# Three dense expert mixtures: order of expert 0's first layer, the turned routing weights and the second biases

## The chip, the cores and the metric

One core of one Trainium2 chip runs the whole program in one launch. Its engines run side by side, each with its own queue in program order, and wait for one another on semaphores: TensorE (PE in the profile) multiplies matrices into PSUM, eight banks of 128 partitions by 512 words; VectorE (DVE) and ScalarE (ACT) work element by element and empty PSUM; GpSimd (POOL) is idle here; SyncE (SP) issues the transfers. The metric is the device time of one execution in microseconds (us).

## What is computed

The program is a Perceiver-like network of twelve layers, each added to x, which holds 512 tokens of 256 features. Four of the layers are mixtures of eight experts. Cut to one token t, the three that the change touches compute

```
moe0  (top 2 of 8, plus one shared expert with weight 1)
      p = softmax(t @ gate_w + gate_b);  c[e] = p[e] if e is among the two largest, else 0
      a, b = split(t @ w1[e] + b1[e]);   y[e] = (silu(a) * b) @ w2[e] + b2[e]
moe1  (top 2 of 8, weights renormalised, no biases)
      y[e] = (silu(t @ gate[e]) * (t @ up[e])) @ down[e]
moe2  (top 1 of 8)
      y[e] = gelu(t @ w1[e] + b1[e]) @ w2[e] + b2[e]
all   x = x + sum over e of c[e] * y[e]
```

The hidden widths are 256 (moe0), 512 (moe1) and 1024 (moe2). In the program every expert sees every token, and c[e] is zero where an expert wasn't chosen: that is what dense means here. The second biases need no expert's result: their part of the sum is `c @ b2`, called the base below.

## The kernel before

The stages run one after another; each waits for the count of stages that are done (`stage_done`). A class `Moe` writes one dense mixture as one function for each engine; its objects are moe0 (9 experts, the first one shared; `nh` = 2 hidden blocks of 128, `glu`), moe1 (8 experts, `nh` = 4, `glu`, no second biases) and moe2 (8 experts, `nh` = 8, no `glu`). A fourth mixture, `Capped`, is a class of its own.

Ahead of a mixture stands a layer norm, which leaves the turned tokens in `hT`. Products are made from split numbers: ScalarE copies a value rounded to a shorter form (high part), VectorE subtracts it from the value (low part), and TensorE multiplies high by high, high by low and low by high. So each product of the experts is three matmuls for each of two halves of the features. x is split first (`x_split`), then expert 0's first and second weights (`act_weights`, `dve_weights`: `w1_split`, `w2_split`); later experts' weights are split while the expert ahead of them runs.

The order of the work is written out by hand, engine by engine:

- TensorE (`pe`, from line 328): the logits, into bank 0; wait for the routing weights `cw` (`cw_ready`); turn them by four transposes into bank 1; wait for VectorE's copy of them, `cwT`; multiply `cwT` by the second biases into banks 6 and 7; wait until VectorE has added these to x (`shifted`). For moe1, without second biases, it waits for `cw_ready` alone. Then the loop over experts: the first layer in blocks of 128 hidden columns (line 366), each into its banks (two banks out of 0 to 3 for `glu`, else one), followed by the second layer into banks 4 to 7 (line 376). A block waits until the block that used its bank has become hidden values: two blocks back with `glu`, four without. An expert's first block is so ahead of its first hidden value by `depth` = 2 or 4 blocks.
- ScalarE (`act`): the high parts of x and of expert 0's weights, the exponential of the logits (in moe1 a second one, after both choices), then for each block the activation (line 415).
- VectorE (`dve`): the low parts, the routing in some twenty small steps on 32 numbers for each partition (lines 442 to 482), the copy of `cwT` (line 486), the addition of the base to x (line 489), and then the loop over experts: for each block the bias and product (line 504 or 508, `glu` only), the high part (511) and the low part (513) of the hidden values; the next expert's weights (394, 397); and x plus `c[e]` times y (518).
- SyncE (`sp`): each expert's weights, two experts ahead, released by the splits of the expert that held the buffer.

Line numbers are those of the kernel before, as in the profile.

Of the kernel before, what the change touches and what calls it, by code (L numbers as in the profile page):

```python
# [17 lines left out]
ALU = mybir.AluOpType  # L18
# [4 lines left out]
P = 128  # L23
B, S, D = 8, 64, 256
N = B * S
T = N // P
# [9 lines left out]
E = 8  # L36
# [29 lines left out]
def program(nc, A, out):  # L66
    with ExitStack() as ctx:
# [10 lines left out]
        x = sb("x", [P, T, D])  # L78
# [33 lines left out]
        ps = ctx.enter_context(nc.psum_tensor("ps", [P, 8, CHUNK], F32))  # L112
# [35 lines left out]
        ident = const("ident")  # L148
        one_row = ones[0:1, :]

        def bank(i, w=CHUNK, p=P):
            return ps[0:p, i, 0:w]
# [71 lines left out]
        def own(v):  # L224

            return v.bitcast(F32)
# [45 lines left out]
        class Moe:  # L272
# [55 lines left out]

            def pe(self, pe, s):
                pe.wait_ge(stage_done, s)  # L330
                for t in range(T):
                    o = ps[:, 0, t * E:(t + 1) * E]
                    if self.rbias:
                        pe.matmul(o, one_row, row(self.rbias), start=True, stop=False)
                    for k in range(K2):
                        ins = pe.matmul(o, hT[:, k, t * P:(t + 1) * P], routers[:, self.router, k, :],
                                        start=(k == 0 and not self.rbias), stop=(k == K2 - 1))
                ins.then_inc(self.logits_ready, 1)
                nE = self.experts
                if self.b2 is not None:  # L340
                    pe.wait_ge(self.cw_ready, self.o + 1)
                    for t in range(T):
                        ins = pe.transpose(ps[0:nE, 1, t * P:(t + 1) * P], self.cw[:, 0:nE, t], ident)
                    ins.then_inc(self.cwT_psum, 1)
                    pe.wait_ge(self.cwT_ready, self.tables + 1)
                if self.b2 is not None:
                    for t in range(T):
                        ins = pe.matmul(ps[:, 6 + t // 2, (t % 2) * D:(t % 2 + 1) * D],
                                        self.cwT[0:nE, t * P:(t + 1) * P], self.b2[:, :], start=True, stop=True)
                    ins.then_inc(self.base_psum, 1)  # L350
                    pe.wait_ge(self.shifted, 2 * self.o + 2)
                else:
                    pe.wait_ge(self.cw_ready, self.o + 1)

                pe.wait_ge(self.x_split, self.o + 1)
                for e in range(self.experts):
# [4 lines left out]
                    for j in range(nh):  # L361
# [6 lines left out]
                        ins.then_inc(hid_psum, 1)  # L368
                    pe.wait_ge(self.w2_split, self.m0 + e + 1)
# [62 lines left out]

            def dve(self, dve, s):
# [7 lines left out]
                logits = ps[:, 0, 0:T * E].rearrange("p (t e) -> p t e", t=T)  # L441
# [41 lines left out]
                nE = self.experts  # L483
                if self.b2 is not None:
                    dve.wait_ge(self.cwT_psum, self.turns + 1)
                    dve.tensor_copy(self.cwT[0:nE, :], bank(1, N, nE)).then_inc(self.cwT_ready, 1)
                if self.b2 is not None:
                    dve.wait_ge(self.base_psum, self.tables + 1)
                    dve.tensor_tensor(x[:, :, :].rearrange("p t d -> p (t d)"),
                                      ps[:, 6:8, :].rearrange("p a b -> p (a b)"),  # L490
                                      x[:, :, :].rearrange("p t d -> p (t d)"), ALU.add)
                    dve.drain().then_inc(self.shifted, 1)
                flat = self.cw.rearrange("p e t -> p (e t)")

                for e in range(self.experts):
                    c, h, g, loads = self.counts(e)
                    for j in range(self.nh):
# [15 lines left out]
                        dve.tensor_tensor(low, full, own(high), ALU.subtract).then_inc(hid_ready, 1)  # L513
                    if e + 1 < self.experts:
                        self.dve_weights(dve, e + 1)
# [2213 lines left out]
```

## Time and profile before

| | |
|---|---|
| median of 3 runs | 2802.33 us (2801.17 to 2802.48) |
| profiled execution | 2802.26 us, of which its span 2800.4 us |
| busy in the span | TensorE 89%, VectorE 58%, ScalarE 42%, GpSimd 11% |
| mean granted clock of TensorE | 0.939 of full speed |
| stretch of moe0, moe1, moe2 up to the end of expert 0's second layer | about 1000 to 1031, 1218 to 1256, 1910 to 1951 us |

The span runs from the first to the last instruction of one profiled execution. A timeline lists an engine's instructions in order of time, like ones merged into a row: start, length, engine, line, operation, what is written and read, how many, and in brackets how long the engine was idle before and what released it. A released "DVEq" is an instruction of VectorE's queue that isn't counted as work, such as a drain that raises a semaphore. Matmul records of float32 come two for each matmul. TensorE's clock has two levels, 1.2 and 2.4 GHz; the granted clock of a window is its mean in parts of 2.4 GHz, so 0.50 is the lower level throughout.

### The profile page before, as it was taken

The page shows a single profiled execution, that of the slowest core. Times are in us where ns is not written, and L with a number is a line of the kernel's source. Part 1 is how long each engine was busy: PE and PEld are TensorE (multiplying, and loading weights), DVE is VectorE, ACT ScalarE, POOL GpSimd, SP SyncE. Part 2 cuts the span into 40 slices and gives each one's busy share as a digit, 9 for nine tenths or more (in the row PEclk, how much of TensorE's full clock was granted, in tenths as well). Part 3 has the DMA queues.
Part 4 walks back from the last instruction along what each step waited for, and adds up shares of the span by engine and source line. Part 5 has one row for each costly group of instructions (what it writes and reads, how often), then busy time and mean ns, then how long its engine had stood idle before and what let it go on. Part 6 is the DMA issues. An engine that isn't in the chain of part 4 may idle for free.

```text
span 2800.4 us, 47631 instructions
## 1 busy us (share of the span) xinstructions
PE 2503.0 (89%) x19582; PEld 1895.0 (68%) x19582; DVE 1614.0 (58%) x3283; ACT 1171.8 (42%) x1943; POOL 296.6 (11%) x265
## 2 busy tenths in 40 slices
PE   6999999789888877869889999978997999999768
PEld 4788888545445466558678888856995777777435
DVE  6665664263463446457677777655665666666342
ACT  3333333123233222332256666633443666666421
POOL 1221111000000000110221111010003111111000
PEclk9999999989899889979999999988998999999779
DMA  3000000101001011022010100011211010000232
GB/s 123 24 24 24 24 24 31 67 16 51 22 30 52 0 57 46 24 92 101 29 47 26 48 26 25 2 61 61 91 46 48 25 49 25 25 25 2 66 123 98
DMA packets 74637, 124.74 MB, mean 45 GB/s; under 512 B 5652, under 2 KB 56118, under 8 KB 74423
## 3 DMA queue, kind: packets, MB, share of 16 engines
q1 hardware_dynamic: 74424, 121.69, 12.7%
q8 instruction: 159, 2.61, 0.4%
q14 instruction: 54, 0.44, 0.0%
HBM read 121.16 MB, written 0.52 MB: 43 GB/s over the span
## 4 chain that ended last, share of the span: by engine, by line
PE 61%; issue 16%; DVE 14%; ACT 4%; DVEq 3%; POOL 1%; DMA 1%; POOLq 0%; SPq 0%; ACTq 0%
PE ps L1369 7%; PE ps L870 7%; PE ps L1346 5%; PE ps L888 5%; PE ps L855 4%; PE ps L813 3%; PE ps L856 3%; PE ps L243 2%; PE ps L839 2%; PE ps L251 2%; PE ps L1740 2%; PE ps L366 2%; PE ps L830 1%; PE ps L1357 1%; DVE w L1145 1%
## 5 line engine op out<-in xcount | busy, mean ns | idle before, releaser
L870 PE MATMUL ps<-consts,w 128*128 128x128 f32 (+1 forms) x1664 | 279.3, 281 | 29.8 <-ACT w L1074 14.9
L1137 DVE TENSOR_REDUCE scratch<-ps 128x1 f32<-128x512 f32 (+1 forms) x512 | 261.9, 567 | 41.9 <-PE ps L856 39.1
L1074 ACT ACTIVATE w<-ps 128x512 f32<-128x512 f32 x256 | 153.0, 598 | 274.4 <-PE ps L870 274.4
L1079 ACT ACTIVATE w<-ps,scratch 128x512 f32<-128x512 f32 (+1 forms) x384 | 256.2, 704 | 24.8 <-DVE scratch L1139 18.4
L1145 DVE COPY w<-ps 128x512 f32<-128x512 f32 (+1 forms) x256 | 125.0, 488 | 229.9 <-PE ps L870 229.2
L366 PE MATMUL ps<-rounded 128*128 128x512 f32 x984 | 236.2, 398 | 18.2 <-DVEq L482 14.1
L870 PEld LDWEIGHTS ps<-consts,w 128*128 128x128 f32 (+1 forms) x1664 | 195.3, 140 | 78.1 <-issue 36.6
L366 PEld LDWEIGHTS ps<-rounded 128*128 128x128 f32 x984 | 186.3, 192 | 61.7 <-DVEq L482 14.2
L1369 PE MATMUL ps<-scratch 128*128 128x256 f32 (+2 forms) x896 | 205.4, 383 | 0.0
L855 PE MATMUL ps<-rounded,hT_rounded 128*128 128x512 f32 (+1 forms) x512 | 201.8, 394 | 2.9 <-POOL rounded L1001 2.4
L813 PE MATMUL ps<-rounded 128*128 128x512 f32 (+1 forms) x768 | 190.0, 386 | 10.6 <-DVE rounded L1116 10.6
L1346 PE MATMUL ps<-rounded,wp_rounded 128*128 128x512 f32 (+1 forms) x768 | 187.5, 380 | 2.5 <-ACT scratch L1467 1.4
L1369 PEld LDWEIGHTS ps<-scratch 128*128 128x128 f32 (+2 forms) x896 | 165.0, 190 | 30.4 <-issue 10.6
L376 PE MATMUL ps<-rounded 128*128 128x256 f32 x1368 | 171.0, 284 | 11.5 <-DVE rounded L513 8.3
L888 PE MATMUL ps<-w,scratch 128*32 128x64 f32 (+1 forms) x6656 | 178.0, 224 | 2.4
L376 PEld LDWEIGHTS ps<-rounded 128*128 128x128 f32 x1368 | 167.2, 192 | 18.1 <-DVE rounded L513 10.1
L856 PE MATMUL ps<-rounded 128*128 128x512 f32 (+1 forms) x512 | 171.1, 367 | 0.0
L813 PEld LDWEIGHTS ps<-rounded 128*128 128x128 f32 x768 | 130.4, 196 | 34.6 <-issue 15.1
L888 PEld LDWEIGHTS ps<-w,scratch 128*32 128x32 f32 (+1 forms) x6656 | 116.5, 110 | 50.9 <-DVE w L1145 22.6
L1346 PEld LDWEIGHTS ps<-rounded,wp_rounded 128*128 128x128 f32 x768 | 126.7, 191 | 31.3 <-issue 9.9
L1458 ACT ACTIVATE scratch<-ps 128x512 f32<-128x512 f32 x64 | 38.2, 597 | 199.9 <-PE ps L1357 199.9
L415 ACT ACTIVATE hn<-ps,cols 128x512 f32<-128x512 f32 x82 | 56.4, 689 | 155.4 <-PE ps L366 153.5
(365 smaller groups left out, 4222.7 us busy)
## 6 DMA issues: line engine op xcount, KB each, us to landing
scratch<-in_ctxT SPq DMA_DIRECT2D x32, 801.0 KB, 5.7
w<-in_w_l SPq DMA_DIRECT2D x16, 1024.0 KB, 7.6
scratch<-in_ctx SPq DMA_DIRECT2D x24, 512.0 KB, 5.2
w<-in_w_l SPq DMA_DIRECT2D x16, 512.0 KB, 4.4
w<-in_w_l SPq DMA_DIRECT2D x27, 256.0 KB, 3.0
scratch<-in_w_l SPq DMA_DIRECT2D x6, 1024.0 KB, 13.1
w<-in_fc_w SPq DMA_DIRECT2D x8, 512.0 KB, 4.6
w<-in_mproj_w SPq DMA_DIRECT2D x4, 1024.0 KB, 7.6
```

The costliest lines, as they stand in the source:

```text
L366: ins = pe.matmul(bank(bk), w[ii][:, k, m * P:(m + 1) * P], self.hT[jj][:, k, :], start=(n == 0 and k == 0), stop=(n == 2 and k == K2 - 1))
L376: ins = pe.matmul(bank(4 + t, D), self.hid[ii][:, m, t * P:(t + 1) * P], w2[jj][:, m, :], start=(m == 0 and n == 0), stop=(m == nh - 1 and ...
L813: ins = pe.matmul(bank(into, w), self.w[i][:, k, m * P:(m + 1) * P], self.xT[x_][:, k, a:a + w], start=(n == 0 and k == 0), stop=(n == 2 a ...
L855: pe.matmul(bank(c, w), self.q_all[:, quad, at:at + 2 * S], keys, start=True, stop=False)
L856: pe.matmul(bank(c, w), self.q_low[:, quad, at:at + 2 * S], keys, start=False, stop=True)\
L870: ins = pe.transpose(ps[0:n, 4, i * P:(i + 1) * P], self.p[J % 2][:, kt * P:kt * P + n], ident)
L888: ins = pe.matmul(ps[at:at + 32, 6, j * S:(j + 1) * S], v[0:n, self.v_at(kt, h):self.v_at(kt, h) + 32], pT[0:n, kt, hh * S:(hh + 1) * S], ...
L1079: act.activation(self.p[J % 2][:, a:z], ps[:, 0:4, :].rearrange("p a b -> p (a b)")[:, a:z], ACT.Exp, bias=self.st[:, J % 2:J % 2 + 1]).th ...
L1137: dve.tensor_reduce(part[:, c:c + 1], bank(c, self.WIDTHS[c]), AX.X, ALU.max)
L1145: dve.tensor_copy(o, i).then_inc(self.pT_dve, 1)
L1346: ins = pe.matmul(bank(c, w), self.q[b % 2][i][:, k, 2 * j * S:(2 * j + 2) * S], self.xT[b % 2][x_][:, k, a:a + w], start=(n == 0 and k == 0),
L1369: ins = pe.matmul(bank(6, D), self.pT[0:n, kt, :], self.m[b % 3][0:n, kt, :], start=(kt == 0), stop=(kt == KT))
```

## The change

In the three dense mixtures TensorE begins expert 0's first layer straight behind the logits, as soon as x and the first weights are split. After `depth` blocks of it (both blocks of moe0, two of moe1's four, four of moe2's eight) come the transposes of `cw` and the multiplication with the second biases, now a function `pe_base`. The waits for the routing weights and for the addition to x stand ahead of expert 0's second layer. On VectorE a function `dve_base` puts the copy of `cwT` behind the hidden values of block 0, and the addition of the base to x behind those of the last of these blocks. The logits move from bank 0 to bank 4 and the turned weights from bank 1 to bank 5, since banks 0 to 3 now take the first layer. ScalarE's and SyncE's code stays as it was.

```diff
+            def pe_base(self, pe):
+                if self.b2 is None:
+                    return
+                nE = self.experts
+                pe.wait_ge(self.cw_ready, self.o + 1)
+                for t in range(T):
+                    ins = pe.transpose(ps[0:nE, 5, t * P:(t + 1) * P], self.cw[:, 0:nE, t], ident)
+                ins.then_inc(self.cwT_psum, 1)
+                pe.wait_ge(self.cwT_ready, self.tables + 1)
+                for t in range(T):
+                    ins = pe.matmul(ps[:, 6 + t // 2, (t % 2) * D:(t % 2 + 1) * D],
+                                    self.cwT[0:nE, t * P:(t + 1) * P], self.b2[:, :], start=True, stop=True)
+                ins.then_inc(self.base_psum, 1)
+
             def pe(self, pe, s):
                 pe.wait_ge(stage_done, s)
                 for t in range(T):
-                    o = ps[:, 0, t * E:(t + 1) * E]
+                    o = ps[:, 4, t * E:(t + 1) * E]
...
                 ins.then_inc(self.logits_ready, 1)
-                nE = self.experts
-                if self.b2 is not None:
-                    pe.wait_ge(self.cw_ready, self.o + 1)
-                    for t in range(T):
-                        ins = pe.transpose(ps[0:nE, 1, t * P:(t + 1) * P], self.cw[:, 0:nE, t], ident)
...
-                    pe.wait_ge(self.shifted, 2 * self.o + 2)
-                else:
-                    pe.wait_ge(self.cw_ready, self.o + 1)
-
                 pe.wait_ge(self.x_split, self.o + 1)
                 for e in range(self.experts):
...
                         ins.then_inc(hid_psum, 1)
+                        if e == 0 and j == depth - 1:
+                            self.pe_base(pe)
+                    if e == 0:
+                        pe.wait_ge(self.cw_ready, self.o + 1)
+                        pe.wait_ge(self.shifted, 2 * self.o + 2)
                     pe.wait_ge(self.w2_split, self.m0 + e + 1)
...
+            def dve_base(self, dve, j):
+                nE, depth = self.experts, 2 if self.glu else 4
+                if j == 0:
+                    dve.wait_ge(self.cwT_psum, self.turns + 1)
+                    dve.tensor_copy(self.cwT[0:nE, :], bank(5, N, nE)).then_inc(self.cwT_ready, 1)
+                if j == depth - 1:
+                    dve.wait_ge(self.base_psum, self.tables + 1)
+                    dve.tensor_tensor(x[:, :, :].rearrange("p t d -> p (t d)"),
+                                      ps[:, 6:8, :].rearrange("p a b -> p (a b)"),
+                                      x[:, :, :].rearrange("p t d -> p (t d)"), ALU.add)
+                    dve.drain().then_inc(self.shifted, 1)
...
                 dve.drain().then_inc(self.cw_ready, 1)
-                nE = self.experts
-                if self.b2 is not None:
-                    dve.wait_ge(self.cwT_psum, self.turns + 1)
-                    dve.tensor_copy(self.cwT[0:nE, :], bank(1, N, nE)).then_inc(self.cwT_ready, 1)
...
                         dve.tensor_tensor(low, full, own(high), ALU.subtract).then_inc(hid_ready, 1)
+                        if e == 0 and self.b2 is not None:
+                            self.dve_base(dve, j)
```

## Rows read from the trace of the kernel before

**Rows 1.** The page, part 4: share of the chain that ended last, by engine.

```profile
PE 61%; issue 16%; DVE 14%; ACT 4%; DVEq 3%; POOL 1%; DMA 1%; POOLq 0%; SPq 0%; ACTq 0%
```

**Rows 2.** Timeline of TensorE, moe0: start us, us, what, count [idle before, releaser].

```profile
1011.20 1.03 PE L343 MATMUL ps<-consts,scratch 128*9 128x128 f32 x4 [5.36 <-DVEq L482]
1013.00 3.78 PE L348 MATMUL ps<-b_l,scratch 9*128 9x256 f32 x8 [0.77 <-DVE scratch L486]
1018.12 7.63 PE L366 MATMUL ps<-rounded 128*128 128x512 f32 x24 [1.35 <-DVEq L492]
1027.24 1.67 PE L376 MATMUL ps<-rounded 128*128 128x256 f32 x12 [1.48 <-issue]
...
1030.65 5.63 PE L366 MATMUL ps<-rounded 128*128 128x512 f32 x24
```

**Rows 3.** Timeline of VectorE, moe0.

```profile
1005.88 0.19 DVE L442 TENSOR_REDUCE scratch<-ps 128x4 f32<-128x32 f32 x1 [1.85 <-PE ps L336]
...
1012.27 0.68 DVE L486 COPY scratch<-ps 9x512 f32<-9x512 f32 x1 [1.15 <-PE ps L343]
1016.82 1.22 DVE L489 TENSOR_TENSOR x<-ps,x 128x1024 f32<-128x1024 f32 x1 [3.87 <-PE ps L348]
1025.11 0.75 DVE L504 SCALAR_TENSOR_TENSOR x<-ps,cols,hn 128x512 f32<-128x512 f32 x1 [7.07 <-ACT hn L415]
...
1026.45 0.69 DVE L513 TENSOR_TENSOR rounded<-x,rounded 128x512 fp32r<-128x512 f32 x1
```

**Rows 4.** Timeline of ScalarE, moe0: expert 0's first activation.

```profile
1023.09 1.28 ACT L415 ACT_TABLE_LOAD   x1 [16.49 <-PE ps L366]
```

**Rows 5.** Timeline of TensorE, moe1.

```profile
1235.88 7.91 PE L366 MATMUL ps<-rounded 128*128 128x512 f32 x24 [14.09 <-DVEq L482]
1245.10 5.73 PE L366 MATMUL ps<-rounded 128*128 128x512 f32 x24 [1.30 <-DVE rounded L513]
```

**Rows 6.** Timeline of VectorE, moe1: expert 0's first weights, low part.

```profile
1225.93 2.29 DVE L394 TENSOR_TENSOR rounded<-w,rounded 128x2048 fp32r<-128x2048 f32 x1 [5.31 <-ACT rounded L386]
```

**Rows 7.** Timeline of ScalarE, moe1.

```profile
1234.25 0.20 ACT L408 ACTIVATE scratch<-scratch 128x4 f32<-128x4 f32 x1 [4.26 <-DVEq L470]
1241.16 1.28 ACT L415 ACT_TABLE_LOAD   x1 [6.71 <-PE ps L366]
```

**Rows 8.** Timeline of TensorE, moe2.

```profile
1914.79 1.02 PE L336 MATMUL ps<-routers,hT 128*128 128x8 f32 x4
1920.31 1.02 PE L343 MATMUL ps<-consts,scratch 128*8 128x128 f32 x4 [4.50 <-DVEq L482]
...
1927.22 12.50 PE L366 MATMUL ps<-rounded 128*128 128x512 f32 x48 [1.35 <-DVEq L492]
1939.56 11.68 PE L376 MATMUL ps<-rounded 128*128 128x256 f32 x96
```

**Rows 9.** Timeline of VectorE, moe2: expert 0's first weights, low part.

```profile
1912.76 2.29 DVE L394 TENSOR_TENSOR rounded<-w,rounded 128x2048 fp32r<-128x2048 f32 x1 [0.51 <-ACT rounded L386]
```

**Rows 10.** Timeline of TensorE, the fourth mixture (Capped), which the change leaves alone.

```profile
2705.01 8.77 PE L2040 MATMUL ps<-hT,w 128*128 128x512 f32 x16
2713.61 1.04 PE L2119 MATMUL ps<-consts,scratch 128*8 128x128 f32 x8
...
2748.21 1.99 PE L2157 MATMUL ps<-b_l,scratch 9*128 9x256 f32 x8
```

**Rows 11.** Windows (us): busy time of each engine, granted clock (PEclk, 1.00 is 2.4 GHz), DMA.

```profile
core 0: us, PE busy (x) PEld busy (x) DVE busy (x) ACT busy (x) POOL busy (x), PEclk, DMA share, GB/s
992.00:993.00 1.00, 0.13 (x1) 0.00 (x0) 0.80 (x3) 0.00 (x0) 0.00 (x0) 1.00 0.00 0
994.00:995.00 1.00, 0.00 (x0) 0.00 (x0) 0.88 (x4) 0.00 (x0) 0.00 (x0) 0.93 0.90 321
1022.00:1023.00 1.00, 1.00 (x5) 0.77 (x5) 0.00 (x0) 0.00 (x0) 0.00 (x0) 0.92 0.00 0
1026.00:1028.00 2.00, 0.76 (x6) 0.79 (x7) 1.85 (x4) 2.00 (x3) 0.00 (x0) 1.00 0.00 0
2708.00:2709.00 1.00, 1.00 (x3) 0.34 (x3) 0.70 (x5) 0.34 (x1) 0.00 (x0) 0.82 0.00 0
```

More of the change, by code:

```diff
@@ L338, in pe @@
                 ins.then_inc(self.logits_ready, 1)
-                nE = self.experts
-                if self.b2 is not None:
-                    pe.wait_ge(self.cw_ready, self.o + 1)
-                    for t in range(T):
-                        ins = pe.transpose(ps[0:nE, 1, t * P:(t + 1) * P], self.cw[:, 0:nE, t], ident)
-                    ins.then_inc(self.cwT_psum, 1)
-                    pe.wait_ge(self.cwT_ready, self.tables + 1)
-                if self.b2 is not None:
[L347 to L350, printed above, removed]
-                    pe.wait_ge(self.shifted, 2 * self.o + 2)
-                else:
-                    pe.wait_ge(self.cw_ready, self.o + 1)
                 pe.wait_ge(self.x_split, self.o + 1)
@@ L440, in dve @@
                 dve.wait_ge(self.logits_ready, self.o + 1)
-                logits = ps[:, 0, 0:T * E].rearrange("p (t e) -> p t e", t=T)
+                logits = ps[:, 4, 0:T * E].rearrange("p (t e) -> p t e", t=T)
                 dve.tensor_reduce(self.mx, logits, AX.X, ALU.max)
@@ L482, in dve @@
                 dve.drain().then_inc(self.cw_ready, 1)
-                nE = self.experts
-                if self.b2 is not None:
-                    dve.wait_ge(self.cwT_psum, self.turns + 1)
-                    dve.tensor_copy(self.cwT[0:nE, :], bank(1, N, nE)).then_inc(self.cwT_ready, 1)
[L487 to L492, printed above, removed]
                 flat = self.cw.rearrange("p e t -> p (e t)")
```

## The prediction

> **What bounds the kernel now.** I read the page first: on the chain that ended last TensorE holds 61% and VectorE 14% [rows 1], so most of the kernel is matmul time, and what can be gained lies where TensorE stands still on that chain. Then I read the timeline of each engine over the start of each of the three dense mixtures, because the change touches nothing else.
>
> In the first mixture (moe0) TensorE ends the logits at about 1005.8 us, when VectorE's first routing step starts; VectorE had been idle 1.85 us by then, so the splits of x and of expert 0's weights, which stand ahead of that step in its queue, were done [rows 3]. From there nothing overlaps: the routing on VectorE, during which TensorE idles 5.36 us; four transposes; the copy of the turned weights; eight matmul records with the second biases; the addition to x. Expert 0's first layer starts at 1018.12 [rows 2, 3]. It needs none of these results: only the split x and the split weights. The reader is to see a serial chain of 12.3 us ahead of work that was ready.
>
> The second mixture (moe1) has no second biases. There TensorE stands still 14.09 us [rows 5]: first for expert 0's weights, whose low part VectorE makes from 1225.93 for 2.29 us, then for the routing [rows 6]. The third (moe2) looks like the first: logits end at 1915.8, first layer starts at 1927.22 [rows 8].
>
> **The change part by part.**
>
> *moe0.* The early blocks. TensorE goes from the logits into expert 0's first layer at 1005.8 in place of 1018.12. In the trace of before the first 24 matmuls take 7.63 us where a later expert's take 5.63 [rows 2]: TensorE's granted clock is at its lower level (1.2 GHz) when they start and rises at about 1022.15, 4.0 us later (mean 0.92 in that microsecond) [rows 11]. In the fourth mixture, which this change leaves alone, dense matmuls directly follow the logits at 2705.01, and the rise comes at about 2708.4, 3.3 us later (mean 0.82) [rows 10, 11]. So the logits, though TensorE records are back to back in them, leave the clock low, and the moved blocks start cold as they did. I take this stage's own durations (4.97 us until ScalarE starts on the first block, 7.63 us for both); by the fourth mixture's rise they would be some 0.4 us shorter, by moe1's 24 in 7.91 us 0.3 longer [rows 4, 5].
>
> Then, with the new order: block 0 done at 1005.8 + 4.97 = 1010.8. ScalarE's table load and activation take 2.02 us until VectorE starts [rows 3, 4], so 1012.8; VectorE's routing ended by 1011.2, when TensorE's transposes were released [rows 2], and doesn't hold it up. The hidden chain (bias and product, high part, low part) lasts 1025.11 to 1027.14, 2.03 us [rows 3]: 1014.85. TensorE has meanwhile done block 1 (1013.45) and the transposes: the fourth mixture's row has eight in 1.04 us at the full clock, so 0.5 for four, 1014.0 [rows 10]. Only now VectorE takes the added wait: the copy, 0.68 us [rows 3], 1015.55. Queued behind that wait on VectorE is the hidden chain of block 1, and the bias matmuls wait for the copy. At the full clock eight such records take 1.99 us (9 x 256 in the fourth mixture) against 3.78 here at the lower one [rows 2, 10]: 1017.6. Beside them VectorE does block 1's chain: 1017.65. The addition, 1.22 us [rows 3], ends at 1018.9, and TensorE's second layer, which waits for it, starts at 1019.0. The second layer then has both hidden blocks and runs without its present 0.2 us of wait: two times about 1.55 us, so that expert 1 starts at 1022.1. It started at 1030.65 [rows 2]. Gain **8.5 us**. Hidden at no cost are expert 1's weight splits: they follow the addition on VectorE and lie beside 3.1 us of second layer; if that cover were gone, the 1.2 us of the first split would be added. Ends: 8.2 with 24 matmuls in 7.91 us, 8.9 with the early rise.
>
> *moe1.* What releases the first layer is now the weight split at 1228.2 [rows 6] and not the routing; 24 matmuls in 7.91 us end at 1236.2. But ScalarE must first do the second exponential, at 1234.25, which waits for VectorE's two one-hots [rows 7]: its activation of block 0 is queued behind that. Block 0 is done by about 1233.4, so ScalarE's table load starts at 1234.47 in place of 1241.16 [rows 7]. From there the sequence is that of before (activation, hidden chain, then TensorE's third block, now at 1245.10 released by VectorE [rows 5]), 6.7 us earlier, and VectorE is free, since its routing ended by 1235.88 [rows 5]. The third block starts at 1238.4, after a stall of 2.2 us in place of 1.30 [rows 5]. Gain **6.7 us**. That number depends little on the clock, since block 0 has a microsecond to spare; it goes to 7.6 at most if the chain were as early as the split.
>
> *moe2.* Four blocks go ahead of the base. The weight split ends at 1915.05, just before the logits (1915.8) [rows 8, 9]. The first 24 of the 48 matmuls took 12.50 - 5.5 = 7.0 us [rows 2, 8]: end 1922.8. The routing is over by 1920.3 [rows 8]. Transposes 0.5 us with 0.1 of waking, copy 0.68 with 0.1, bias matmuls 1.99: 1926.25. Then blocks 4 to 7 at the full clock, 5.5 us, to 1931.75, when the second layer begins; it began at 1939.56 [rows 8]. The addition to x (1.22 us) and the conversions run on VectorE beside blocks 4 to 7 and cost nothing; without that cover it would be the 1.22. Gain **7.8 us**; with a late rise (24 in 7.91 us) 6.9.
>
> *What costs nothing.* The logits in bank 4 and the turned weights in bank 5 are the same instructions on other banks. SP's queue and the loads are untouched: later experts' loads are released by the same splits, earlier or at the same time as their use.
>
> *A rule weighed.* After dense work the clock lasted from 992.1 to about 994.9, 2.7 us, without a matmul (mean 0.93 in that microsecond) [rows 11]; with 0.76 us of matmuls in 2 us it stayed at its upper level [rows 11]. The new stretch in moe0 between the first and second layers is 5.5 us long, with 2.5 us of light matmuls in it; in moe2 it is 3.4 us, with the same 2.5. No row shows whether such work keeps the clock up. The Trainium skill, "TensorE: Matmul & The Clock Gate", section on psum-queue depth-cycling, says that short idles between groups of matmuls on changing banks can make the clock go down and up again. By that rule the trace agrees neither way; it is the first rival, priced from rows below.
>
> **The sum.** 8.5 + 6.7 + 7.8 = 23.0 us. The stages follow one another, each mixture's end releases the next layer norm, and so the sum reaches the end. The profiled execution took 2802.26 us, 2800.4 of it span; the median of the three runs is 2802.33, the same. 2802.3 - 23.0 = **2779.3 us**.
>
> **The rivals.**
>
> 1. *The clock falls in the new stretch.* For: it is longer than 2.7 us in moe0 and moe2. Against: it holds matmuls. Price: the work after it runs at half speed until the next rise, 3.3 to 4.0 us later. In moe0 the second layer of about 0.13 us each would take up to 0.21, 1.0 to 1.5 us lost, and some of the bias matmuls 0.9; in moe2 blocks 4 to 7 lose 1.5 to 2 us. In all 2.5 to 5 us: 2781.8 to 2784.3, about **2783**. 18%.
>
> 2. *The early work slows the routing, or is held.* VectorE's chain of some 20 small steps now runs beside dense matmuls, and ScalarE's and VectorE's in-order queues could hand the gain back. If routing took half as long again, moe0 would lose 1.1 us (2.7 more, of which VectorE has 1.6 free), moe1 the whole 3.3 and moe2 nothing: 2783.7. If the first layer waited until the routing's end (the change then doesn't do what it says), it would start at 1011.2, 1235.9 and 1920.3, that is 5.4, 7.7 and 4.5 us later than above, and 3.1 + 0 + 3.3 us would be left: **2796**. Against: the splits end ahead of the logits [rows 3, 9], and no result of the routing is read by the first layer. 7%.
>
> 3. *The clock stays low through expert 0* (slower than before). If light work between dense blocks kept TensorE at 1.2 GHz until expert 1, the dense blocks would take about twice as long: in moe0 3.4 + 3.1 + 1.8 us more (first layer, second layer, bias), against a gain of 8.5; in moe1 8.3 + 5.9 against 6.7; in moe2 9.5 + 11.7 + 1.8 against 7.8. That is 22 us slower, **2825**; it decides from the point at which the rise comes so late that more than 23 us of doubling are paid, that is about half of expert 0's matmuls. For: the clock stayed low through the present bias matmuls, and first blocks start low. Against: the two rises shown came 4.0 and 3.3 us after dense work began, the second straight behind logits [rows 10, 11]. 3%.
>
> **How the numbers follow.** Forecast 2779.3, 72%; its own ends are 2778.9 (early rise in moe0) and 2780.5 (late rise in moe0 and moe2). Every later stage that begins at the low clock starts 8 to 23 us earlier, and its rise can come sooner or later by the 0.7 us that lies between the two rises shown, at half price; over the stages that follow I allow 2 us to each side, an estimate: 2776.5 to 2782.5. With the first rival the range goes to 2784.3. It leaves out the second and third rivals and some of the tails. About 0.2% (5.6 us) can be told from no change. Faster by over 0.2%: forecast, first rival and most of the second, 94%; within 0.2%: 3%; slower: 3%.
>
> **What would show it.** In the changed kernel's trace: first-layer matmuls within 0.2 us of the logits in moe0 and moe2, near 1228.2 in moe1; VectorE's small steps beside them at their present length; eight bias records in about 2.0 us (3.8 would mean the low clock); the second layer of expert 0 at about 1019 (moe0) and 1931.8 (moe2), the third block of moe1 near 1238.4 less what was gained before it; a granted clock of 1.00 between the first and second layers. Wrong would be: first layers that wait, a granted clock of 0.50 after the bias matmuls, or another stage longer than before by more than a microsecond.

## The result, and the profile after

| | before | after |
|---|---|---|
| median, 6 runs each | 2802.40 us (2799.74 to 2804.86) | 2788.12 us (2784.58 to 2790.94) |
| ratio, 95% interval | | 0.9948 [0.9935, 0.9961] |
| the same, a second time (9 and 5 runs) | 2803.78 us | 2785.76 us, 0.9937 [0.9924, 0.9950] |
| profiled execution, and its span | 2802.26, 2800.4 us | 2784.89, 2783.1 us |

The kernel became 14.3 us faster, 18.0 in the second comparison. Forecast were 23.0, and 2788.1 lies above the range (2776.5 to 2784.3). In the profiled execution, the expert stages show all the steps of the prediction in their order, but several are longer than forecast. The timeline of TensorE after, in moe0 (columns as in [rows 2]):

```profile
1001.86 7.06 PE L365 MATMUL ps<-rounded 128*128 128x512 f32 x24
1008.75 0.60 PE L336 MATMUL ps<-consts,scratch 128*9 128x128 f32 x4
1010.96 3.19 PE L340 MATMUL ps<-b_l,scratch 9*128 9x256 f32 x8 [1.60 <-DVE scratch L441]
1015.54 4.39 PE L380 MATMUL ps<-rounded 128*128 128x256 f32 x24 [1.39 <-issue]
1019.76 5.62 PE L365 MATMUL ps<-rounded 128*128 128x512 f32 x24
```

The first layer (now line 365) starts with the end of the logits. The transposes (336) take 0.60 us, the forecast 0.5. But the bias matmuls (340) take 3.19 us, where 1.99 were forecast, and expert 1's first layer starts 4.22 us after the second layer (380) did, where 3.1 were forecast. VectorE in the same stretch:

```profile
1002.04 0.19 DVE L458 TENSOR_REDUCE scratch<-ps 128x4 f32<-128x32 f32 x1 [1.86 <-PE ps L351]
...
1008.29 0.75 DVE L510 SCALAR_TENSOR_TENSOR x<-ps,cols,hn 128x512 f32<-128x512 f32 x1 [1.01 <-ACT hn L419]
...
1010.23 0.67 DVE L441 COPY scratch<-ps 9x512 f32<-9x512 f32 x1
...
1014.18 1.22 DVE L444 TENSOR_TENSOR x<-ps,x 128x1024 f32<-128x1024 f32 x1 [1.36 <-PE ps L340]
```

The first routing step (458) shows when the logits ended; the hidden chain of block 0 starts at 1008.29, the copy (441) at 1010.23, the addition (444) at 1014.18. From the logits' end to expert 1's first layer it is now 17.72 us; it was 24.8 [rows 2, 3].

moe1, TensorE and then ScalarE:

```profile
1219.36 7.51 PE L365 MATMUL ps<-rounded 128*128 128x512 f32 x24 [5.87 <-issue]
1229.45 7.37 PE L365 MATMUL ps<-rounded 128*128 128x512 f32 x24 [2.58 <-DVE rounded L519]
```

```profile
1225.29 0.21 ACT L412 ACTIVATE scratch<-scratch 128x4 f32<-128x4 f32 x1 [4.26 <-DVEq L486]
1225.51 1.28 ACT L419 ACT_TABLE_LOAD   x1
```

The third block starts at 1229.45, released by VectorE's hidden values as before; ScalarE's table load for the first activation follows its second exponential (412) without a gap, as forecast. But blocks three and four take 7.37 us; they took 5.73 [rows 5]. moe2, TensorE:

```profile
1901.14 7.96 PE L365 MATMUL ps<-rounded 128*128 128x512 f32 x24
1908.94 0.60 PE L336 MATMUL ps<-consts,scratch 128*8 128x128 f32 x4
1910.31 1.99 PE L340 MATMUL ps<-b_l,scratch 8*128 8x256 f32 x8 [0.77 <-DVE scratch L441]
1912.23 7.35 PE L365 MATMUL ps<-rounded 128*128 128x512 f32 x24
1919.42 11.68 PE L380 MATMUL ps<-rounded 128*128 128x256 f32 x96
```

Here the bias matmuls have their 1.99 us, but blocks 4 to 7 behind them take 7.35 us in place of 5.5. What the slow stretches have in common is in the windows of the trace after (busy times, then PEclk, the granted clock):

```profile
core 0: us, PE busy (x) PEld busy (x) DVE busy (x) ACT busy (x) POOL busy (x), PEclk, DMA share, GB/s
1005.00:1008.70 3.70, 3.70 (x18) 2.99 (x17) 2.10 (x11) 1.97 (x2) 0.00 (x0) 1.00 0.00 0
1008.70:1011.00 2.30, 0.70 (x6) 0.33 (x4) 2.15 (x5) 1.99 (x3) 0.00 (x0) 1.00 0.00 0
1011.00:1015.50 4.50, 3.15 (x8) 1.99 (x8) 2.90 (x4) 0.16 (x1) 0.00 (x0) 0.57 0.00 0
1015.50:1019.70 4.20, 4.16 (x24) 4.19 (x25) 2.65 (x5) 0.00 (x0) 0.00 (x0) 0.65 0.26 76
...
1226.80:1229.40 2.60, 0.07 (x1) 0.00 (x0) 1.87 (x5) 1.08 (x2) 0.00 (x0) 1.00 0.00 0
1229.40:1236.60 7.20, 7.15 (x24) 5.77 (x25) 3.39 (x6) 0.60 (x1) 0.00 (x0) 0.76 0.01 2
1908.90:1912.20 3.30, 2.53 (x13) 1.66 (x11) 2.47 (x5) 0.69 (x1) 0.00 (x0) 1.00 0.37 129
1912.20:1919.40 7.20, 7.20 (x25) 5.78 (x25) 5.03 (x9) 2.06 (x3) 0.00 (x0) 0.76 0.00 0
```

In moe0 the clock is at 1.00 at the end of the first layer and through the transposes, then 0.57 in the stretch of the bias matmuls and 0.65 in the second layer. In moe1 it is still 1.00 while TensorE waits 2.58 us, then 0.76 in the blocks behind that wait. In moe2 it is 1.00 during the light work, 0.76 in the dense blocks after it. A mean between 0.50 and 1.00 is a stretch with both levels in it. So TensorE reached 2.4 GHz in the first dense blocks, dropped back to 1.2 GHz in or just behind the new stretch of light work and waiting, and climbed again while dense work ran.

### The profile page after: what moved, and what is told of

It is laid out like the page before. It is cut to its first block, busy times and chain, and to the rows that moved or that the text cites. A ratio compares the mean times of both kernels' runs of the same rounds, so it can differ in the third digit from the quotient of the medians.

```text
span 2783.1 us, 47631 instructions
## 1 busy us (share of the span) xinstructions
PE 2503.1 (90%) x19582; PEld 1897.5 (68%) x19582; DVE 1615.2 (58%) x3283; ACT 1172.8 (42%) x1943; POOL 297.0 (11%) x265
## 4 chain that ended last, share of the span: by engine, by line
PE 61%; issue 17%; DVE 14%; ACT 4%; DVEq 3%; POOL 1%; DMA 1%; POOLq 0%; SPq 0%; ACTq 0%
PE ps L1377 7%; PE ps L878 7%; PE ps L1354 5%; PE ps L896 5%; PE ps L863 4%; PE ps L821 4%; PE ps L864 3%; PE ps L243 2%; PE ps L847 2%; PE ps L251 2%; PE ps L1748 2%; PE ps L365 2%; PE ps L838 1%; PE ps L1365 1%; DVE w L1153 1%
## 5 line engine op out<-in xcount | busy, mean ns | idle before, releaser
L1377 PEld LDWEIGHTS ps<-scratch 128*128 128x128 f32 (+2 forms) x896 | 165.0, 190 | 30.4 <-issue 10.6
```

The costliest lines, as they stand in the source:

```text
L1377: ins = pe.matmul(bank(6, D), self.pT[0:n, kt, :], self.m[b % 3][0:n, kt, :], start=(kt == 0), stop=(kt == KT))
```

## Where the time went, stage by stage

A stage is counted from VectorE's variance step in the layer norm ahead of it (line 178) to the same step of the next norm, so that the pieces add up to the span. "Early" is all that runs ahead of moe0, "later" all behind moe0 that isn't moe1 or moe2. All in us, one trace for each row; the kernels are those of the next section.

| kernel | early | moe0 | moe1 | moe2 | three mixtures | later | span |
|---|---|---|---|---|---|---|---|
| before | 996.1 | 117.95 | 163.81 | 204.88 | 486.6 | 1317.7 | 2800.4 |
| before, second trace | 993.8 | 117.96 | 163.60 | 205.14 | 486.7 | 1317.6 | 2798.1 |
| after | 992.2 | 110.86 | 158.23 | 199.26 | 468.3 | 1322.5 | 2783.1 |
| after, second trace | 996.9 | 110.89 | 158.90 | 198.55 | 468.3 | 1322.7 | 2787.9 |
| new order in moe0 alone | 997.4 | 112.42 | 162.08 | 204.89 | 479.4 | 1318.1 | 2794.9 |
| in moe1 alone | 994.7 | 117.99 | 157.42 | 206.17 | 481.6 | 1319.3 | 2795.6 |
| in moe2 alone | 994.1 | 117.97 | 163.30 | 198.56 | 479.8 | 1321.1 | 2795.1 |
| after, long extra matmuls in the waits | 992.5 | 108.38 | 156.86 | 197.03 | 462.3 | 1321.7 | 2776.5 |
| after, short extra matmuls in the waits | 997.2 | 113.73 | 157.58 | 199.04 | 470.4 | 1312.7 | 2780.2 |
| after, bias product at expert 1 | 992.9 | 105.87 | 158.22 | 196.79 | 460.9 | 1319.6 | 2773.4 |
| that, with moe1's third block early | 991.3 | 105.91 | 153.55 | 197.23 | 456.7 | 1320.4 | 2768.4 |
| before, long extra matmuls in the waits | 992.5 | 115.19 | 160.93 | 201.36 | 477.5 | 1322.3 | 2792.3 |

The reader is to see three things. The three mixtures are 18.3 us shorter in both traces after than in both before, not 23.0. The later stages are 5.0 us longer in both traces after. And the early part, which has no mixture in it, moves between 991 and 997 us from execution to execution whatever the kernel: it makes up 2.3 of the 2.3 us between the two traces of before, and 4.7 of the 4.8 us between the two after. 18.3 less 5.0 is 13.3 us, against 14.3 and 18.0 measured. So of the 9.7 us that are missing from the forecast 4.7 are missing in the mixtures, and 5.0 were lost behind them.

## The experiments

Two theories stood against each other: A, the clock falls in the new stretches, in the same places each time; B, the slow places are chance. The runs are told in groups of what they tell apart.

**The changed kernel again.** No edit.

> The changed kernel once more, for a second trace and more times. Two theories for the 9 us that are missing from the forecast gain of 23. Theory A, clock: in the new stretches between expert 0's dense blocks TensorE falls to its lower clock; in the first trace that took 1.2 us (bias matmuls 3.19 instead of 1.99) and 1.3 us (second layer 4.39 instead of 3.1) in moe0, 1.6 us in moe1 (third and fourth block 7.37 instead of 5.73) and 1.8 us in moe2 (blocks 4 to 7 in 7.35 instead of 5.5). It expects the same places slow again, by 4 to 6 us in all, and the three mixture stages some 18 us shorter than before, not 23. Theory B, spread: those dips and the longer other stages (self1 +2.1, cross3 +2.7 us) are chance, differ from execution to execution, and go either way. It expects other places slow this time, and other stages longer or shorter by 0 to 4 us. Time 2784 to 2791 by both.

The bias matmuls took 3.18 us and the second layer 4.39 in moe0, blocks three and four 7.25 in moe1, blocks 4 to 7 7.18 in moe2: the same places, within 0.2 us. The three mixtures sum to 468.3 us in both traces. B falls for the mixtures. That the sums agree so closely is in part luck: moe1 was 0.7 us longer this time, with its first weights split 0.8 us later in the stage, and moe2 0.7 us shorter.

**The kernel before again.** No edit.

> The kernel before once more, for a second trace: how much its stages differ from execution to execution, against which the others are read. Theory A expects its three mixture stages to sum to 486.6 us as in the first trace, within 2; theory B expects them 3 to 5 us shorter or longer. Stages outside the mixtures: 2312 to 2320 us by both, as in the traces so far.

486.7 against 486.6 us, with each mixture within 0.3. So the mixtures' 18.3 us are a property of the two kernels. The stages outside them took 2311.4 us, 0.6 below what was expected. The time was 2799.9 us.

**One mixture at a time.** The new order in one object of the class, the old one in the other two. TensorE's part, with a remark for the other two kernels; VectorE's part is switched in the same way:

```diff
+                if self.o != 0:            # 1, 2 in the other two kernels
+                    if self.b2 is not None:
+                        self.pe_base(pe)
+                        pe.wait_ge(self.shifted, 2 * self.o + 2)
+                    else:
+                        pe.wait_ge(self.cw_ready, self.o + 1)
...
-                        if e == 0 and j == depth - 1:
+                        if self.o == 0 and e == 0 and j == depth - 1:
                             self.pe_base(pe)
...
```

> The new order in moe0 alone; moe1 and moe2 wait as before (logits and turned weights in the new banks). The moe0 stage should be 7 us shorter than before (6.5 to 8.5, as its clock falls), moe1 and moe2 within 2 us of before. Theory A expects the bias matmuls or the second layer of moe0 slow again. Time about 2795.

> The new order in moe1 alone. Theory A expects the moe1 stage 5 to 5.6 us shorter than before (6.7 less the fall of the clock behind the 2.6 to 2.9 us wait, blocks three and four 7.2 us), moe0 and moe2 as before within 2 us. Theory B: 4 to 7 us, as chance has it. Time about 2797.

> The new order in moe2 alone. Theory A expects the moe2 stage 5.6 to 6.3 us shorter than before, with blocks 4 to 7 of expert 0 slow again (about 7.3 us), moe0 and moe1 as before within 2 us. Theory B: 5 to 8 us, blocks 4 to 7 at 5.7 in some executions. Time about 2797.

Measured: the changed stages are 5.5, 6.4 and 6.3 us shorter, 18.2 in sum, which is what the whole change shows; the times of one execution each were 2796.76, 2797.52 and 2796.97 us. moe0 alone came out a microsecond below what was expected (6.5 to 8.5), since its second layer was slower still (5.46 us). moe1 alone gained more than the 5 to 5.6 us expected by A, though its blocks three and four were slow again (7.20 us): its first weights were split 12.5 us into the stage, in the two traces of the changed kernel 13.2 and 14.0 us. A stage whose order isn't changed moved by up to 1.7 us (moe1 in the first of the three, with its first weights 1.3 us sooner).

**Long matmuls in the waits.** Dense matmuls whose results nobody reads, where TensorE stood still:

```diff
+            def pe_fill(self, pe, n, bk):
+                for i in range(n):
+                    pe.matmul(bank(bk), self.w1[0]["hi"][:, 0, 0:P], self.hT["hi"][:, 0, :], start=True, stop=True)
...
                 ins.then_inc(self.cwT_psum, 1)
+                self.pe_fill(pe, 6 if self.glu else 3, 4)
                 pe.wait_ge(self.cwT_ready, self.tables + 1)
...
                 ins.then_inc(self.base_psum, 1)
+                if self.glu:
+                    self.pe_fill(pe, 5, 4)
...
+                        if e == 0 and j == depth - 1 and self.b2 is None:
+                            self.pe_fill(pe, 9, 5)
                         if e == 0 and j == depth - 1:
```

> The changed kernel with extra dense matmuls whose results nobody reads, put only where TensorE stood waiting: in moe0 six behind the transposes and five behind the bias matmuls, in moe1 nine behind the first two blocks, in moe2 three behind the transposes, about 0.23 us each. Theory A expects the granted clock to stay at 1.00 through these stretches: bias matmuls about 2.0 us and second layer about 3.1 in moe0, third and fourth block 5.7 in moe1, blocks 4 to 7 in 5.5 in moe2: 4 to 6 us less than the changed kernel, 2782 to 2784. Theory B expects the time of the changed kernel within 1.5 us, 2787 to 2789, or more where the extra matmuls end late.

The timeline of TensorE in moe0 of this kernel (331 is the extra work), and the windows of the three new stretches with the dense work behind them:

```profile
1009.39 1.64 PE L331 MATMUL ps<-rounded 128*128 128x512 f32 x6
1011.22 1.99 PE L345 MATMUL ps<-b_l,scratch 9*128 9x256 f32 x8 [0.19 <-DVE scratch L450]
1013.14 1.41 PE L331 MATMUL ps<-rounded 128*128 128x512 f32 x5
1014.60 3.11 PE L389 MATMUL ps<-rounded 128*128 128x256 f32 x24
```

```profile
1009.40:1017.50 8.10, 7.86 (x46) 6.21 (x44) 7.35 (x12) 2.05 (x3) 0.00 (x0) 1.00 0.01 2
1223.60:1232.00 8.40, 7.77 (x34) 6.09 (x34) 5.36 (x10) 1.90 (x4) 0.00 (x0) 1.00 0.01 2
1906.35:1915.20 8.85, 8.78 (x40) 6.76 (x39) 7.51 (x13) 2.77 (x5) 0.00 (x0) 1.00 0.20 69
```

The clock is 1.00 throughout all three. The bias matmuls take 1.99 us, the second layer 3.11; blocks three and four of moe1 take 5.76, blocks 4 to 7 of moe2 5.73. The mixtures sum to 462.3 us, 24.4 less than before and 6.1 less than the changed kernel: work added, time saved. The time was 2780.77 us (0.9917 [0.9903, 0.9931]). This is A's case, a little better than the 2782 to 2784 us that it expected, and it bears out the forecast's own arithmetic (23.0) with the clock that the forecast had assumed.

**Short matmuls in the same waits.** The same weights and places, but 8 columns each in place of 512, and three times as many (the edit against the run above, without the counts):

```diff
-                    pe.matmul(bank(bk), self.w1[0]["hi"][:, 0, 0:P], self.hT["hi"][:, 0, :], start=True, stop=True)
+                    pe.matmul(bank(bk, E), self.w1[0]["hi"][:, 0, 0:P], self.hT["hi"][:, 0, 0:E], start=True, stop=True)
```

> The run with extra matmuls in TensorE's waits, with the same weights and places, but each moves 8 columns in place of 512, and three times as many of them (18 and 16 in moe0, 28 in moe1, 9 in moe2). TensorE is as little idle as there. If any instruction keeps the clock up, this is as fast as with the long ones: bias matmuls 2.0, second layer 3.1 in moe0, blocks three and four of moe1 5.7, blocks 4 to 7 of moe2 5.7, about 2781. If only work like the dense blocks does (theory A as the logits and the bias matmuls suggest), the clock falls as in the changed kernel: 3.2, 4.4, 7.2 and 7.3 us, about 2786 to 2788.

TensorE in moe0, and windows in moe0 and moe1:

```profile
1014.01 2.15 PE L331 MATMUL ps<-rounded 128*128 128x8 f32 x18
1016.09 3.49 PE L345 MATMUL ps<-b_l,scratch 9*128 9x256 f32 x8
1019.51 3.58 PE L331 MATMUL ps<-rounded 128*128 128x8 f32 x16
1022.95 4.74 PE L389 MATMUL ps<-rounded 128*128 128x256 f32 x24
```

```profile
1013.65:1023.00 9.35, 9.35 (x48) 8.13 (x46) 6.83 (x10) 2.15 (x3) 0.00 (x0) 0.65 0.01 2
...
1231.50:1234.60 3.10, 3.10 (x30) 3.07 (x28) 2.36 (x5) 1.24 (x3) 0.00 (x0) 1.00 0.13 47
1234.60:1241.70 7.10, 7.10 (x25) 5.71 (x26) 3.03 (x6) 0.60 (x1) 0.00 (x0) 0.76 0.00 0
```

TensorE's records are back to back (busy 9.35 us of 9.35 in moe0, 3.10 of 3.10 in moe1), yet the clock falls as in the changed kernel: bias matmuls 3.49 us, blocks three and four of moe1 7.33 us at 0.76, where the window before them had 1.00. The mixtures sum to 470.4 us. In moe0 the short matmuls also ended late and held the second layer up by 2.5 us, so moe1 is the cleaner case: there 3.18 us of them stand where the changed kernel waited 2.58 us. So it is not standing still as such that lets the clock fall here: 8-column matmuls without a gap in the records didn't hold it, 512-column ones in the same places did. The time was 2787.89 us (0.9958 [0.9944, 0.9973]), as expected for this outcome, but its executions lie between 2781.95 and 2792.57, so the stages say more than the time.

**The bias product at expert 1.** The second biases are multiplied ahead of expert 1's second layer, into the unused halves of y's banks, and expert 0's second layer no longer waits for the addition:

```diff
...
-                        pe.wait_ge(self.shifted, 2 * self.o + 2)
+                        if self.b2 is not None:
+                            pe.wait_ge(self.cwT_ready, self.tables + 1)
                     pe.wait_ge(self.w2_split, self.m0 + e + 1)
+                    if e == 1 and self.b2 is not None:
+                        for t in range(T):
+                            pe.wait_ge(y_used, 4 * c - 4 + t + 1)
+                            pe.matmul(ps[:, 4 + t, D:2 * D], self.cwT[0:self.experts, t * P:(t + 1) * P],
+                                      self.b2[:, :], start=True, stop=True)
...
+                        if e == 1 and self.b2 is not None:
+                            dve.drain()
+                            dve.tensor_tensor(x[:, t, :], ps[:, 4 + t, D:2 * D], x[:, t, :], ALU.add).then_inc(y_used, 1)
...
```

> The changed kernel with the bias product taken out of expert 0: the turned weights are still made behind the first blocks, but the second biases are multiplied at expert 1, ahead of its second layer, into the unused halves of y's banks, and added to x beside y. Expert 0's second layer then waits for the hidden values and the copy only. By both theories moe0's wait for the addition (1.4 us), the bias matmuls and their wait go from expert 0 (about 5.3 us from the first layer's end to expert 1's start in place of 10.6), and 2.0 us come back at expert 1: 3.3 us less in moe0, about 0.8 in moe2. Theory A expects besides that the shorter stretches keep the clock up in moe0 and moe2, 2 to 4 us more; moe1 stays as slow as in the changed kernel. So 2781 to 2783 by A, 2784 by B.

TensorE in moe0 of this kernel (381 is the second layer, 360 expert 1's first layer, 373 the bias product), and a window from the first layer's end to expert 1's start:

```profile
1011.69 1.66 PE L381 MATMUL ps<-rounded 128*128 128x256 f32 x12 [1.63 <-DVE scratch L442]
1013.56 1.69 PE L381 MATMUL ps<-rounded 128*128 128x256 f32 x12 [0.22 <-DVE rounded L514]
1015.09 5.63 PE L360 MATMUL ps<-rounded 128*128 128x512 f32 x24
1020.65 1.99 PE L373 MATMUL ps<-b_l,scratch 9*128 9x256 f32 x8
```

```profile
1009.50:1015.00 5.50, 3.65 (x29) 3.16 (x28) 5.20 (x9) 2.15 (x3) 0.00 (x0) 1.00 0.00 0
```

The second layer starts after 1.63 us of waiting and runs at full speed, the clock stays at 1.00 without any extra work, and the bias matmuls take 1.99 us between dense blocks. moe0 is 12.1 us shorter than before and moe2 8.1, against 7.1 and 5.6 in the changed kernel; moe1, where nothing was edited, stays at 158.22. The mixtures took 460.9 us, 7.4 less than in the changed kernel; A expected 6.1 to 8.1 there. By an estimate 4.7 of them are the clock, if moe0 and moe2 gained by it what they gained with the long matmuls (2.5 and 2.2); the rest is the shorter way to expert 1. The time was 2775.18 us (2774.55 to 2777.00), 0.9898 [0.9883, 0.9914], below the 2781 to 2783 that A expected; in the traces the later stages were 2.9 us shorter too (1319.6 against 1322.5), which the edit wasn't meant to change.

**moe1's third block early.** In the kernel of the last run, the third block of moe1's expert 0 goes into banks 6 and 7, so that TensorE has dense work where it waited:

```diff
+            def pair(self, e, j):
+                return (0, 2, 6, 0)[j] if self.o == 1 and e == 0 else 2 * (j % 2)
...
-                        pe.wait_ge(hid_ready, h + (j - depth + 1))
+                        pe.wait_ge(hid_ready, h + (j - depth + 1 - (self.o == 1 and e == 0)))
...
                                 pe.wait_ge(y_used, 4 * c - 4 + t + 1)
+                                if self.o == 1 and e == 0 and t == 2:
+                                    pe.wait_ge(hid_ready, h + 3)
...
```

> The run with the bias product at expert 1, and besides in moe1 the third block of expert 0 goes into banks 6 and 7, which are free then, so that TensorE doesn't stand waiting behind the first two blocks (2.9 us in that run, after which the clock fell and blocks three and four took 7.27 us in place of 5.7). If the wait is what lets the clock fall (theory A), block three follows without a gap, the clock stays at 1.00, and expert 1 of moe1 starts 2.5 us (wait) and 1.5 us (clock) earlier: about 2771. If the fall is chance (theory B), the blocks are slow all the same and only the wait's 2.5 us go, most of it given back at the second layer, which then waits for hidden values: 2773 to 2775.

TensorE in moe1, and a window of its last blocks:

```profile
1211.55 13.16 PE L363 MATMUL ps<-rounded 128*128 128x512 f32 x48 [5.79 <-issue]
1224.54 6.25 PE L386 MATMUL ps<-rounded 128*128 128x256 f32 x48
```

```profile
1218.00:1224.50 6.50, 6.50 (x29) 5.13 (x28) 5.31 (x13) 2.72 (x4) 0.00 (x0) 1.00 0.11 35
```

All four blocks run in one piece of 13.16 us, the last ones at 1.00, and moe1 is 4.7 us shorter than in the run before. Of these 2.9 are the wait, some 1.5 the clock (7.27 us there, 5.7 at 1.00), and 0.7 only an earlier start of the first layer (12.6 us into the stage, against 13.3). The second layer gives back 0.3 us (6.25 in place of 5.92). The span of 2768.4 us is the shortest of all. The median, 2774.40 us (2770.15 to 2779.63; 0.9904 [0.9888, 0.9921]; 2771 was expected), can't be told from the run before: the 4 us are within the spread of the early and later parts. Both kernels beat the one before and the changed one: the run before by 10.6 us against the changed kernel on the same chip, this one, by its ratio, about as much.

**The kernel before, with long matmuls in its waits.** The old order, no overlap; 14, 2 and 5 extra matmuls in moe0's waits, 24 in moe1's, 11, 2 and 5 in moe2's, as `pe_fill` above:

> The kernel before, its order as it was, with dense matmuls whose results nobody reads in the waits for routing, copy and addition ahead of expert 0: 14, 2 and 5 in moe0, 24 in moe1, 11, 2 and 5 in moe2. It takes the cold start alone, without any overlap. Theory A (such stretches cost time through the clock) expects the bias matmuls at 2.0 us in place of 3.8, transposes at 0.6 in place of 1.0 and the first 24 matmuls at 5.6 to 5.8 us in place of 7.0 to 7.9: 4.2 us less in moe0, 2.2 in moe1, 3.6 in moe2, 10 in all, 2793. Theory B expects the clock to rise at its own times: within 2 us of the kernel before.

TensorE in moe0 (331 is the extra work, 375 the first layer):

```profile
1007.65 0.61 PE L350 MATMUL ps<-consts,scratch 128*9 128x128 f32 x4 [0.78 <-DVEq L491]
1008.01 0.71 PE L331 MATMUL ps<-rounded 128*128 128x512 f32 x2
1009.03 1.99 PE L356 MATMUL ps<-b_l,scratch 9*128 9x256 f32 x8 [0.30 <-DVE scratch L495]
1010.95 1.87 PE L331 MATMUL ps<-rounded 128*128 128x512 f32 x5
1012.61 6.83 PE L375 MATMUL ps<-rounded 128*128 128x512 f32 x24
```

The mixtures are 2.8, 2.9 and 3.5 us shorter, 9.2 of the 10 expected: transposes 0.6, bias matmuls 1.99, moe1's first 24 matmuls 5.73, moe2's 48 in 11.17. In moe0, where 4.2 us were expected, the first layer stayed slow (6.83 us): the clock fell once more behind the bias matmuls, though TensorE's idle times were only 0.8 and 0.3 us there and long matmuls stood between. So long matmuls held the clock in five of the six mixtures in which they were tried. The time was 2797.52 us (0.9976 [0.9966, 0.9987]), 6.5 us less than before on the same chip and not the 2793 expected: the later stages, at 1322.3 us, gave 4.6 back. So about 9 us of the old order's cost in the mixtures were the clock and not the order, and could be had there without moving anything.

## Why the prediction was wrong

**Right: the order and its cost at a given clock.** The first layers start where they were put; the routing steps keep their 0.19 us beside dense matmuls; the three stretches shrink as worked out. With the clock held, the mixtures gave 24.4 us against 23.0. From the end of its weight split to its third block moe1 took 10.2 us in place of 16.9, the 6.7 forecast.

**Wrong: the term for the new stretch.** In moe0 the prediction priced the bias matmuls by the fourth mixture's row, 1.99 us [rows 10], and the second layer at 3.1. That row comes from a stretch of dense blocks in which the clock was up. They measured 3.19 and 4.2, with the clock at 0.57 and 0.65. In moe2, 5.5 us for blocks 4 to 7 measured 7.35, and the first 24 matmuls took 7.96 us, at the late end that the prediction named (7.91). In moe1 the prediction saw the stall of 2.2 us in place of 1.30 and gave the blocks behind it no term for the clock: its condition for a fall, longer than 2.7 us, was read at one place of the trace. The stall measured 2.58 us, the clock fell behind it all the same, and 1.6 us were lost there. What the prediction called the first rival was the case, at 18%. Its price was given as 2.5 to 5 us, though its own terms add up to 2.5 to 4.4; the long matmuls put it at 6.1, of which 2.5 are moe0, 2.2 moe2 and 1.4 moe1, which wasn't in it. The sign that the prediction had named for this, a low clock after the bias matmuls, was there in moe0.

**The rule of the Trainium skill.** The Trainium skill, "TensorE: Matmul & The Clock Gate", section on psum-queue depth-cycling, says of a kernel that cycles through PSUM banks that short idles between its groups of matmuls made the clock go down and up again. The prediction left it undecided; the trace after agrees: the clock fell and came back once in each mixture (0.57, 0.76 and 0.76 in the windows above), with idle times of 1.60 and 1.39 us in moe0, 2.58 in moe1 and 0.77 in moe2. Idle time alone isn't the whole of it here: in the run with short matmuls moe1 had none between TensorE's records, and the clock fell to the same 0.76.

**Wrong as well: the allowance for the later stages.** The prediction allowed 2 us to either side for later stages' clock. They took 5.0 us more in both traces after (4.8 and 5.1). It took both errors to leave the range: with the mixtures' 18.3 us alone the time would have been 2784.0, just inside its end at 2784.3, and the forecast with 5.0 us more is 2784.3. That another stage would be longer by more than a microsecond was among the prediction's own signs of being wrong. Two of these stages carry most of it: self1 (attention ahead of moe1) took 2.1 us more in both, cross3 (attention behind moe2) 2.7 and 2.1. In cross3 it is one stretch, 33.6 us into the stage, first before, then after:

```profile
2144.50:2151.30 6.80, 5.64 (x38) 5.10 (x38) 2.93 (x7) 1.80 (x3) 4.36 (x6) 1.00 0.00 1
```

```profile
2124.40:2131.20 6.80, 5.65 (x26) 5.56 (x26) 0.97 (x3) 1.24 (x3) 4.35 (x6) 0.50 0.00 1
```

The same place has 1.00 before and 0.50 after; TensorE is busy for about 5.6 us in each, but with 38 matmul records before and 26 after. (GpSimd, idle in all the windows of the mixtures above, works here: 4.36 and 4.35 us.) The clock has a mean of 0.50 from 33.6 to 39.6 us into cross3 in four of the twelve traces, and these four alone have cross3 at 536.0 to 536.6 us; in the other eight the mean is 0.83 to 1.00 and cross3 takes 531.1 to 534.0 us. self1 takes 45.2 us in the four traces whose moe0 is as before, and 46.7 to 47.3 us in the eight in which moe0 was changed in any way. The new order as such isn't the reason: the kernel before with extra matmuls is among the four of cross3 and the eight of self1, with the later stages at 1322.3 us, and the changed kernel with short matmuls has them at 1312.7. What decides where in a later stage the clock is low was not tested; that it goes with the time at which the stage begins is only a guess, and the cause of these 5.0 us stays open.

**The other rivals.** The routing wasn't slowed and no first layer was held: from the logits' end to the end of routing moe0 takes 5.2 us, against 5.3 before. Nor did the clock stay low through expert 0: it rose in every first layer, and fell later.

## What to carry to other kernels

Price a step by a row that has the same clock, and ask what TensorE does in the microseconds ahead of it: in the changed kernel, a few microseconds of small matmuls or waiting between dense blocks brought the mean clock of the dense work behind them to 0.65 to 0.76. When waits are closed, look where the remaining ones end up, and put dense work into them: moving the bias product between dense blocks of expert 1 took another 7.4 us out of the mixtures, and even work that nobody reads took out 6.1, though it didn't hold the clock in every place. Judge a change of this size by stages in two traces of each kernel, because the rest of the program moved by 5 to 10 us: the later stages lay between 1312.7 and 1322.7 us, the early part between 991.3 and 997.4.

## What was not expected of the hardware

Matmuls of 8 columns, back to back for 3.1 us, didn't keep TensorE's clock at 2.4 GHz for the dense blocks behind them (0.76 in the next 7.1 us), while 9 matmuls of 512 columns in the same place did (1.00). That is one trace; in its moe0 and moe2 the clock fell as well. And extra work made both kernels faster: 6.1 us in the mixtures of the changed kernel, 9.2 us in those of the kernel before.
